# Relation products of triple width and scalings by the group in a four-layer graph network

### What does this kernel compute?

```python
x = _layernorm(x + _L0_gnn_ref(x, edge_index, L0_gnn_W, L0_gnn_b))   # deg, dinv, h = x @ W.T, sums over dst
x = _layernorm(x + _L1_gnn_ref(...))
x = _layernorm(x + _L2_gnn_ref(...))
x = _layernorm(x + _L3_gnn_ref(...))
...
def _L3_gnn_ref(H, W_node, W_rel, attvec, rel_emb, src, dst, rel, num_nodes):
    Wh = H @ W_node.T
    Wr = rel_emb[rel] @ W_rel.T
    h_i = Wh[src]
    h_j = Wh[dst]
    a = attvec[0]
    e_ij = h_i @ a[:D] + h_j @ a[D:2 * D] + Wr @ a[2 * D:]
    e_ij = jax.nn.leaky_relu(e_ij, NEG_SLOPE)
    ...
    msg = h_j + Wr
    H_out = jax.ops.segment_sum(alpha[:, None] * msg, src, num_segments=num_nodes)
```

### What was edited?

In the last layer's edge stage the three parts of the relation table are one right-hand side of 195 columns: a tile has two relation products and then the node product into the first 65 columns. VectorE sums the three parts out of PSUM at the head of its step, ScalarE copies only the scores, and the store takes 64 of 65 columns. The fillers after the transposes and after the products go, and `expand` keeps one per window. In the preparation VectorE scales the rows of a whole group, scales the own parts and adds the two in a step of its own.

```diff
-            def scale_rows(g):                     # on ScalarE
...
-                for c in range(G):
-                    last = nc.scalar.activation(yw[:, g % 4, c, :], both_p[g % 3][:, c, 0:D], ACT.Copy,
-                                                scale=n.inv[:, g * G + c:g * G + c + 1])
-            in_turn([(copy_turned, 3), (scale_rows, 5)] + by_group(hist.scalar(act)))
+            in_turn([(copy_turned, 3)] + by_group(hist.scalar(act)))
...
+            def scale_rows(g):                     # on VectorE
...
+                nc.vector.tensor_tensor(yw[:, g % 4], both_p[g % 3][:, :, 0:D], per_node(n.inv, g), ALU.mult).then_inc(yw_made, 1)
             def own_rows(g):
+                nc.vector.tensor_tensor(n.acc[:, tiles, :], both_p[g % 3][:, :, D:2 * D], per_node(root, g),
+                                        ALU.mult).then_inc(own_made, 1)
+            def add_rows(g):
+                dve.wait_ge(own_made, g + 1)
                 dve.wait_ge(yw_made, g + 1)
-                for c in range(G):
-                    last = nc.vector.scalar_tensor_tensor(
-                        n.acc[:, g * G + c, :], both_p[g % 3][:, c, D:2 * D],
-                        root[:, g * G + c:g * G + c + 1], yw[:, g % 4, c, :], ALU.mult, ALU.add)
-            in_turn([(own_rows, 6)] + by_group(hist.vector(dve)))
+                nc.vector.tensor_tensor(n.acc[:, tiles, :], n.acc[:, tiles, :], yw[:, g % 4], ALU.add).then_inc(rows_added, 1)
+            in_turn([(scale_rows, 5), (own_rows, 5), (add_rows, 6)] + by_group(hist.vector(dve)))
...
-        msg = [ps(f"msg{m}", [P, G, A]) for m in range(2)]
+        msg = [ps(f"msg{m}", [P, G, LO]) for m in range(2)]
...
-                sp.dma_start(n.msgs[:, g * G:(g + 1) * G, :].rearrange("p t d -> p (t d)"),
-                             rows_of(outs[:, g % 4])).then_inc(msgs_out[g % 4], 16)
+                sp.dma_start(n.msgs[:, g * G:(g + 1) * G, :],
+                             outs[:, g % 4, :, 0:D]).then_inc(msgs_out[g % 4], 16)
...
                 mm.then_inc(turns_made, 1)
-                stir(1)
...
-                    pe.matmul(msg[g % 2][:, c, :], lhsT=feat[:, g % 2, edges], rhs=n.node_w[:], start=True, stop=False)
                     for h in range(2):
-                        for part in range(3):
-                            mm = pe.matmul(msg[g % 2][:, c, :], lhsT=hot[:, g % 2, h, edges], rhs=n.rel_rows[:, h, part, :],
-                                           start=False, stop=(h == 1 and part == 2))
+                        pe.matmul(msg[g % 2][:, c, 0:3 * A], lhsT=hot[:, g % 2, h, edges],
+                                  rhs=n.rel_rows[:, h].rearrange("r s d -> r (s d)"), start=(h == 0), stop=False,
+                                  skip_group_check=True)
+                    mm = pe.matmul(msg[g % 2][:, c, 0:A], lhsT=feat[:, g % 2, edges], rhs=n.node_w[:], start=False, stop=True,
+                                   skip_group_check=True)
                 mm.then_inc(msg_made, 1)
-                stir(STIR)
...
-                rouse(pe, n, rows_of(spread[w % 2]), AWAKE if w % 16 == 2 else STIR)
+                rouse(pe, n, rows_of(spread[w % 2]), 1)
...
-                nc.scalar.copy(near[:, g * G:(g + 1) * G], msg[g % 2][:, :, D]).then_inc(near_made, 1)
-                nc.scalar.copy(outs[:, g % 4], msg[g % 2][:, :, 0:D]).then_inc(outs_made, 1)
-            in_turn([(copies, 2), (copy_rows, 4)])
+            def copy_near(g):
+                act.wait_ge(outs_made, g + 1)
+                nc.scalar.copy(near[:, g * G:(g + 1) * G], outs[:, g % 4, :, D]).then_inc(near_made, 1)
+            in_turn([(copies, 2), (copy_near, 5)])
...
+            def sum_parts(g):                      # on VectorE
+                dve.wait_ge(msg_made, g + 1)
...
+                nc.vector.tensor_reduce(outs[:, g % 4], msg[g % 2][:, :, 0:3 * A].rearrange("p c (s d) -> p c d s", s=3),
+                                        AX_X, ALU.add).then_inc(outs_made, 1)
-            in_turn([(own_scores, 0), (hots, 1), (node_hots, 1), (add_spread, 3)])
+            in_turn([(sum_parts, 4), (own_scores, 0), (hots, 1), (node_hots, 1), (add_spread, 3)])
```

More of the change, by code:

```diff
@@ L478, in prepare_phase @@
         own_made = sem("own_made")
+        rows_added = sem("rows_added")
         block = ctx.enter_context(nc.Block())
@@ L509, in copy_turned @@
                 nc.scalar.copy(xt[0:D, g % 2], xt_p[g % 2][:].rearrange("p c e -> p (c e)")).then_inc(xt_copied, 1)
-            def scale_rows(g):
[L512 to L515, removed]
-                for c in range(G):
-                    last = nc.scalar.activation(yw[:, g % 4, c, :], both_p[g % 3][:, c, 0:D], ACT.Copy,
-                                                scale=n.inv[:, g * G + c:g * G + c + 1])
-                last.then_inc(yw_made, 1)
-            in_turn([(copy_turned, 3), (scale_rows, 5)] + by_group(hist.scalar(act)))
+            in_turn([(copy_turned, 3)] + by_group(hist.scalar(act)))
         @block.vector
@@ L529, in _ @@
             nc.vector.tensor_tensor(n.inv_deg[:], n.inv[:], n.inv[:], ALU.mult)
-            def own_rows(g):
-                dve.wait_ge(yw_made, g + 1)
-                for c in range(G):
-                    last = nc.vector.scalar_tensor_tensor(
-                        n.acc[:, g * G + c, :], both_p[g % 3][:, c, D:2 * D],
-                        root[:, g * G + c:g * G + c + 1], yw[:, g % 4, c, :], ALU.mult, ALU.add)
-                last.then_inc(own_made, 1)
-            in_turn([(own_rows, 6)] + by_group(hist.vector(dve)))
+            def scale_rows(g):
+                dve.wait_ge(both_made, g + 1)
+                if g >= 4:
+                    dve.wait_ge(yw_out[g % 4], 16 * (g // 4))
+                    dve.wait_ge(rows_added, g - 3)
+                nc.vector.tensor_tensor(yw[:, g % 4], both_p[g % 3][:, :, 0:D], per_node(n.inv, g), ALU.mult).then_inc(yw_made, 1)
+            def own_rows(g):
+                tiles = slice(g * G, (g + 1) * G)
+                nc.vector.tensor_tensor(n.acc[:, tiles, :], both_p[g % 3][:, :, D:2 * D], per_node(root, g),
+                                        ALU.mult).then_inc(own_made, 1)
+            def add_rows(g):
+                tiles = slice(g * G, (g + 1) * G)
+                dve.wait_ge(own_made, g + 1)
+                dve.wait_ge(yw_made, g + 1)
+                nc.vector.tensor_tensor(n.acc[:, tiles, :], n.acc[:, tiles, :], yw[:, g % 4], ALU.add).then_inc(rows_added, 1)
+            in_turn([(scale_rows, 5), (own_rows, 5), (add_rows, 6)] + by_group(hist.vector(dve)))
+            dve.wait_ge(rows_added, NG)
             hist.prefix(dve)
@@ L1294, in att_phase @@
         hot = sb("hot", [RH, 2, 2, E], BF16)
-        outs = sb("outs", [P, 4, G, D])
+        outs = sb("outs", [P, 4, G, A])
         own_x = sb("own_x", [P, WIN, D])
@@ L1367, in _ @@
             regs = [pe.alloc_register(f"{name}_slot{i}") for i in range(2 * WIN)]
[L1369 to L1376, removed]
             def turn(g):
@@ L1391, in weigh @@
                     pe.wait_ge(outs_made, g - 1)
-                    pe.wait_ge(near_made, g - 1)
                 for c in range(G):
                     edges = slice(c * P, (c + 1) * P)
-                    pe.matmul(msg[g % 2][:, c, :], lhsT=feat[:, g % 2, edges], rhs=n.node_w[:], start=True, stop=False)
                     for h in range(2):
-                        for part in range(3):
-                            mm = pe.matmul(msg[g % 2][:, c, :], lhsT=hot[:, g % 2, h, edges], rhs=n.rel_rows[:, h, part, :],
-                                           start=False, stop=(h == 1 and part == 2))
+                        pe.matmul(msg[g % 2][:, c, 0:3 * A], lhsT=hot[:, g % 2, h, edges],
[3 more added lines that the diff above has]
+                                   skip_group_check=True)
                 mm.then_inc(msg_made, 1)
-                stir(STIR)
             def expand(w):
-                spread_by[0] = w + 1
                 pe.load(regs[0:WIN], n.slots[0:1, w, 0:WIN])
@@ L1467, in hots @@
                 last.then_inc(hots_made, 1)
+            def sum_parts(g):
+                dve.wait_ge(msg_made, g + 1)
+                if g >= 4:
+                    dve.wait_ge(msgs_out[g % 4], 16 * (g // 4))
+                    dve.wait_ge(near_made, g - 3)
+                nc.vector.tensor_reduce(outs[:, g % 4], msg[g % 2][:, :, 0:3 * A].rearrange("p c (s d) -> p c d s", s=3),
+                                        AX_X, ALU.add).then_inc(outs_made, 1)
             def node_hots(w):
```

### Where does the old version spend its time?

One profiled execution on the slowest core, in us unless ns is written; L12 is line 12 of the kernel. 1 busy time (PEld: TensorE's weight loads), 2 busy tenths in 40 slices (PEclk: granted clock), 3 DMA queues, 4 the chain that ended last, 5 costly groups with the idle time before them and its releaser, 6 DMA issues. The chain is left out here.

```text
span 5231.9 us, 76334 instructions
## 1 busy us (share of the span) xinstructions
PE 3706.3 (71%) x23857; PEld 2882.3 (55%) x24143; DVE 2989.8 (57%) x7089; ACT 1017.1 (19%) x2350; POOL 2879.3 (55%) x2649
## 2 busy tenths in 40 slices
PE   6685666666678445555555697699998299998894
PEld 5675555555556323333333576588877166665673
DVE  8775555555555713232332677788885555223776
ACT  7684111111110211111111001211110211111002
POOL 0000677777772277777777233777740476663334
PEclk9898776766668755555555799899999586777997
DMA  5132111111112311111111133322222333332235
GB/s 118 57 93 71 35 38 38 37 37 38 37 38 67 127 46 38 38 38 37 38 38 36 47 90 101 104 67 69 70 71 81 138 104 93 98 96 66 76 89 133
DMA packets 364386, 357.82 MB, mean 68 GB/s; under 512 B 168716, under 2 KB 256318, under 8 KB 364022
## 3 DMA queue, kind: packets, MB, share of 16 engines
q1 hardware_dynamic: 226198, 236.58, 15.6%
q0 software_dynamic: 75264, 65.18, 6.1%
q10 hardware_dynamic: 62560, 51.34, 2.9%
HBM read 234.89 MB, written 130.78 MB: 70 GB/s over the span
## 5 line engine op out<-in xcount | busy, mean ns | idle before, releaser
L1023 POOL DMA_INDIRECT edges_got<-x,cols_dst x784 | 793.4, 1012 | 242.6 <-issue 238.5
L1358 POOL DMA_INDIRECT edges_got<-x,cols_src x392 | 409.4, 1044 | 242.7 <-issue 136.8
L1193 POOL DMA_INDIRECT edges_got<-x,cols_dst x392 | 450.5, 1149 | 123.4 <-issue 119.3
L824 POOL TENSOR_TENSOR sums_win<-sums_win,alpha 128x512 f32<-128x512 f32 x196 | 224.8, 1147 | 515.4 <-DMA sums_win<-msgs 515.2
L735 POOL DMA_INDIRECT sorted_src<-edges_moved,edges_place x392 | 437.4, 1116 | 125.5 <-issue 123.6
L1037 PE MATMUL edges_turned<-ident,edges_got 128*128 128x128 f32 x392 | 109.3, 434 | 548.0 <-DMA edges_got<-x,cols_dst 548.0
L935 POOL DMA_INDIRECT edges_got<-y,cols_dst x392 | 399.7, 1020 | 154.8 <-issue 154.5
L1128 DVE TENSOR_TENSOR edges_outs<-edges_sent_p,edge_b 128x256 f32<-128x256 f32 x98 | 41.6, 424 | 720.4 <-PE edges_sent_p L1053 720.4
L642 DVE CUSTOM_DVE_ANT_0 edges_picked<-edges_found,edges_lo_hot 128x256 bf16<-128x256 f32 x392 | 165.1, 421 | 433.3 <-DMA sorted_src<-edges_moved,edges_place 420.5
L865 PEld LDWEIGHTS edges_sums<-edges_win,edges_step_hot 128*128 128x128 f32 x3136 | 386.7, 194 | 29.6 <-issue 6.3
L865 PEld LDWEIGHTS sums_sums<-sums_win,sums_step_hot 128*128 128x128 f32 x3136 | 380.4, 192 | 29.1
(11 more groups left out here) (369 smaller groups left out, 8064.4 us busy)
## 6 DMA issues: line engine op xcount, KB each, us to landing
edges_win<-msgs SPq DMA_DIRECT2D x196, 256.0 KB
sums_win<-msgs SPq DMA_DIRECT2D x196, 256.0 KB
x<-acc ACTq DMA_DIRECT2D x84, 448.0 KB
msgs<-edges_outs SPq DMA_DIRECT2D x294, 128.0 KB
edges_keys<-step_keys SPq DMA_DIRECT2D x98, 256.0 KB
edges_got<-x,cols_dst POOLq DMA_INDIRECT x1176
prepare_xin<-xpad SPq DMA_DIRECT2D x98, 128.0 KB, 2.2
y<-prepare_yw SPq DMA_DIRECT2D x98, 128.0 KB, 1.7
```

What stands on the lines that cost most here:

```text
L824: nc.gpsimd.tensor_tensor(rows, rows, n.alpha[:, bass.ds(e, WIN)].unsqueeze(2).broadcast_to([P, WIN, D]), ALU.mult).then_inc(weighed, 1)
L1023: pool.indirect_dma_start(out=got[:, m, c, end * D:(end + 1) * D], out_offset=None, in_=rows, in_offset=bass.IndirectOffsetOnAxis(ap=n.col ...
L1193: pool.indirect_dma_start(out=got[:, m, c, :], out_offset=None, in_=rows, in_offset=bass.IndirectOffsetOnAxis(ap=n.cols_dst[:, g, 0, c:c + ...
L1358: pool.indirect_dma_start(out=got[:, g % GOT, c, :], out_offset=None, in_=rows, in_offset=bass.IndirectOffsetOnAxis(ap=n.cols_src[:, g, c: ...
```

### How long did it take before?

| what | value |
|---|---|
| median of 3 runs | 5275.46 us (5271.4 to 5278.14) |
| profiled execution: its own time, its span | 5233.57 us, 5231.9 us |
| busy over the span | PE 3706.3 us, PEld 2882.3, DVE 2989.8, ACT 1017.1, POOL 2879.3 |
| 4190 to 4800 us (within the last layer's edge stage, 610 us) | PE 578.06 us busy, DVE 225.00, ACT 86.17, POOL 387.04; granted clock 0.76 |
| 190 to 470 us (preparation, 280 us) | PE 223.95 us busy, DVE 204.37, ACT 226.57; granted clock 0.99 |
| VectorE, product of 128x256 float32 with an operand in PSUM (line 1128) | 424 ns |

### What was predicted before the run?

In the last edge stage GpSimd was to bound groups at the upper clock and TensorE at the lower; 98 groups in some 606 us, 20 us less, with the preparation unchanged, gave 5255 us, range 5165 to 5320.

### Faster or slower?

New time over old: 0.9746, so faster.

| | before | after |
|---|---|---|
| median | 5273.92 us (5271.4 to 5278.14, 4 runs) | 5140.57 us (5134.36 to 5145.56, 4 runs) |
| ratio | | 0.9746, 95% interval 0.9729 to 0.9763 |
| profiled execution: its own time, its span | 5233.57, 5231.9 us | 5145.56, 5143.8 us |
| preparation, first to last row product | 194.1 to 465.6 us: 271.5 us | 194.3 to 429.2 us: 234.9 us |
| last edge stage, first to last relation product | 4182.5 to 4808.6 us: 626.1 us | 4158.2 to 4718.6 us: 560.4 us |

The kernel became 133 us faster by the medians. The two traces show 88 us, because the profiled execution before lies 40 us under the others of its kernel. They place it in the two stages that the diff touches: 37 us in the preparation, 66 us in the last edge stage, and some 15 us the other way in stages that the diff leaves alone.

The account below looks back on a forecast made before the run.

Parts of the forecast that it names:

- a group at the lower clock: Last layer's edge stage: after the change a group takes 6.75 us of TensorE at the lower clock, 4.4 us at the upper.
- The clock: Last edge stage: without the fillers the granted clock falls from 0.76 to about 0.65, a third of the time at the upper level.
- the strongest way to a slower kernel: Last edge stage: clock low throughout, groups of 6.75 to 7 us, kernel about 5315 us; chance of slower 0.30.
- GpSimd's limit of some 5.2 us a group: Last edge stage: GpSimd's gathers, some 508 us for all 392, limit a group at the upper clock to 5.2 us.
- VectorE's reduction: Last edge stage: VectorE gains under 1 us a group, stays below 5.2 us and does not move the end.
- The preparation: Preparation, 274 us: ScalarE's 88.7 us of scalings go to VectorE, before the histogram's hot rows; no change, within 10 us.

### Why was the prediction wrong?

The forecast was 5255 us, within 5165 to 5320 us; the kernel took 5140.57 us, 133 us under before instead of about 20 us.

**Main cause.** Some 98 of the 133 us were gained in the last layer's edge stage and some 32 us in the preparation. TensorE bounds the edge stage in both kernels. At the lower clock a group of four tiles took 7.47 us before the change and takes 5.76 us after it, and the 1.71 us are the four fillers (products of zeros) that a group lost, 0.43 us each. The changed kernel runs the whole stage at the lower clock, and yet its groups are shorter than the 6.39 us that the kernel before averaged over both levels.

The fillers' removal alone does not reach that. Step by step towards the change, the new preparation is worth 32 us (5271 to 5239 us), the fillers' removal from the old products 53 us (to 5186 us, a group at 6.16 us), the node product behind the relation products of its tile 18 us (to 5168 us; by the two traces' stages 10.5 us), the copies' move to VectorE nothing that shows (5168 us), and the wide products 28 us (to 5141 us). What the wide products gain lies behind them. A tile takes 1.06 us with six narrow or two wide ones, but the eight products that spread the scores over the edges took 0.60 us behind narrow ones and 0.26 us behind wide ones, the whole difference between groups of 6.10 us and 5.76 us. The operations that work out their addresses ended 0.4 us after the first of them had started behind narrow products, and 2.2 us before it behind wide ones.

In another order of these steps the shares differ. With the fillers kept, the new order of the products alone brought the kernel from 5239 to 5131 us, 108 us. In the old order TensorE stood idle in front of the fillers, 24.7 us in the stage by the records, and in the group looked at this was while registers for the spreading products were loaded. In the new order 4.2 us are left of it, a group at the upper clock fell from 5.52 us to 5.06 us, and the granted clock in the stage rose from 0.73 to 0.92. The change does not collect this, since it also takes the fillers out: behind the new order their removal costs 29 to 37 us, and with the fillers put back the changed kernel took 5110.74 us. The forecast priced neither the order nor what short products do to the instructions behind them.

**The step that failed: a group at the lower clock was put at 6.75 us.** It took 5.76 us. The forecast let the wide relation products save 0.11 us a tile (0.33 us for 0.44 us); they saved nothing, 0.44 us in both forms. The larger error is the rest. With 0.95 us a tile, 2.95 us of the 6.75 us were left for a group's other instructions, and those took 1.52 us (5.76 us less four tiles of 1.06 us). The trace before had that number: a group at the lower clock took 7.47 us, less four tiles of 1.06 us and less four fillers of 0.43 us it is 1.52 us. With 5.76 us for 6.75 us the stage comes to 564 us, 62 us less than the 626 us before, and with the preparation's 32 us the kernel to an estimated 5181 us. The 40 us or so that are left are about as much as the profiled execution, from which the 626 us were read, lay under the median; that they belong to this stage is not shown.

**The clock.** The forecast expected it to fall from 0.76 to about 0.65, and named a clock that stays low throughout as the strongest way to a slower kernel, at 5315 us. That condition came true, with 0.50 in every window of the stage, and its consequence did not: 98 groups of 5.76 us are less than the 626 us before. That the fillers had kept the clock up was right: it stood at 0.73 to 0.92 in the runs that keep them and at 0.50 in those with one per window.

**GpSimd's limit of some 5.2 us a group** was near (5.5 us a group where it was reached), but the change does not reach it: the stage takes 560 us and GpSimd still waits 39 us for TensorE. With the fillers put back into the changed kernel it does: GpSimd waited 0.6 us, the stage took 534 us and the kernel 5110.74 us, 30 us less than the change.

**VectorE's reduction** of the three parts was said to be under 1 us a group and off the end: it took 0.97 us, and TensorE had no gap in the stage. That was right.

**The preparation** was called no change, within 10 us; it gained some 30 us. The forecast let VectorE's scalings take ScalarE's place at full length in front of the histogram's hot rows. In the changed kernel they start 0.34 us apart (320.99, 321.33 and 321.67 us in one group) though each is listed with 0.42 us, and VectorE no longer waits 75 us for ScalarE. ScalarE, rid of its scalings, has the hot rows ready sooner: TensorE's histogram waited 10.4 us for them, and 51.9 us with the scalings on ScalarE. With the scalings alone put back on ScalarE the preparation went from 235 us to 271 us and the kernel to 5173.39 us, so the move is the cause.

**What stays open.** Why the kernel before takes 5270 us and more in most executions and 5234 us in the profiled one is not shown; the kernel with only the preparation changed scatters alike (5214 to 5251 us), those with one filler per window by 4 to 13 us. The register loads and address operations stand in the traces, but no run changes them alone. Whether the order of the products still counts with two wide ones was not run. Why the granted clock rose to 0.92 with the new order and the fillers, while it stays at 0.50 in the changed kernel, where TensorE has no gap at all, is not shown.

A sentence from the Trainium skill, "TensorE: Matmul & The Clock Gate", section "Back-to-back issue gap", bears on the products' width: for products by themselves it puts the spacing at their columns over 1.2 GHz at the lower clock, which is an estimated 0.325 us for the 390 columns of a tile in either form. The trace agrees on the steps (0.054 us on average from one product of 65 columns to the next) and that both forms cost the same. The 0.44 us of a tile are some 0.12 us more than that estimate; with six narrow products they lie between the last of them and the node product behind it.

### What carries over to other kernels?

On TensorE, many short products can cost less in themselves than behind them: look at how late the next instructions start after a run of them, and at what the queue does in between, and try another instruction last before merging anything. Whether fillers that keep the clock up pay depends on the work around them: here their removal gained 53 us behind the old order of products and cost 29 to 37 us behind the new one. Test them again after each change, in both directions. A two-level clock calls for a price per group at each level, taken from a stretch of the trace at that level, before a mean clock is guessed; here the trace before held 7.47 us for a group at the lower one.

### What did the runs show of the hardware?

- At the lower clock, six products of 65 columns and two of 195 columns took the same 0.44 us a tile; at the upper one six took 0.30 us (in the kernel with the new preparation alone) and two 0.27 us (in the changed kernel with its fillers put back).
- The same eight spreading products, with addresses from registers, took 0.26 us at the lower clock where their address operations had ended 2.2 us before the first of them, and 0.60 us where these ended 0.4 us after it. Loading the registers took 0.59 us for each of two loads a group.
- The granted clock stood at its lower level although TensorE was busy for the whole stretch: 0.50 in the change's edge stage, with 550.00 of 550.00 us busy.
